# Attention with a gated feed-forward: row maxima made eight couples ahead of their scores in place of one head pair ahead

## The chip, the core and the metric

One core of a Trainium2 chip. The metric is the device time of one execution in microseconds (us); lower is better. Engines are named as in the profile: PE is TensorE (matmuls; PEld is its weight load), DVE is VectorE, ACT is ScalarE, POOL is GpSimd, SP is the engine whose queue issues most of the DMAs.

## The reference

Four sequences of 1024 tokens with 128 features, 16 heads of 64, in fp32. Cut to what matters:

```python
q, k, v = (split_heads(x @ w) for w in (w_q, w_k, w_v))
attn = softmax(einsum('bnqd,bnkd->bnqk', q, k) * 64 ** -0.5)
o = einsum('bnqk,bnkd->bnqd', attn, v)
y = layernorm(merge_heads(o) @ w_proj + b_proj + x) * ln_gamma + ln_beta
x = layernorm(x + y)
h = silu(x @ wg.T) * (x @ wu.T)
out = layernorm(x + h @ wd.T)
```

The softmax subtracts the row maximum before the exponential. The change concerns how early that maximum is made.

## The kernel before, in words

The work is cut into 32 head pairs (4 sequences by 8 pairs of heads), number p from 0 to 31; n is p + 1, q is p - 1, r is p - 2. For each pair, 16 score tiles are made: step = 0 to 15, of 128 keys by 512 queries for both heads at once. Steps 0 to 7 belong to the first 512 queries (c = 0), 8 to 15 to the second (c = 1). Scores lie with keys on the partitions, so the maximum of a query is not at hand there. It is made from scores of its own: `max_tiles` (L764 on PE, L1006 on DVE) makes a "couple", 128 queries by 512 keys of both heads in one fp16 product, two matmuls (L780) into two PSUM banks, and DVE reduces it (L1008). There are 16 couples in a pair (MAXJ). `join_max` (L1011) joins them on DVE, `turn_max` (L784) turns the result on PE into a row (L786), `keep_max_rows` (L561) copies it from PSUM on ACT, and `place_max` (L387) moves it on SP's queue with one DMA per head into `m_tile`. A fifth product in `score` (L805), of ones and `m_tile`, then subtracts the maximum inside PSUM.

What a pair does on PE, in order (L881 to L910): the K and Q projections of pair n (L734), the output projection of pair r (L841), the V projection of n (L741), and then 16 steps. Each step makes one couple of pair **n**, the pair after, and one score tile of pair p: two and eight matmuls. Behind step 8 and step 15 stands a visit (`VISITS`, L224), in which the eight weighted sums of one c are made (`weigh`, L809, 32 fp32 matmuls of L822). So the steps run as nine and seven. In the second visit, ahead of `weigh` 11, stands `turn_max(n)`. Behind the first visit stands `spread_sum(q)` (L826), the denominators of the pair before. In front of the first pair all 16 couples of pair 0 are made alone, then the feed-forward weights are turned (`turn_ffn`, L726), then comes `turn_max`.

PSUM has eight banks. Banks 0 to 3 are the ring of two for the scores, which ACT empties with an exponential (L581). Banks 4 to 7 hold the couples, two at a time, and share bank 4 with `o_ps` (the weighted sums), bank 7 with `turned_ps`, banks 4 and 5 with the output projection (`late`). A couple may be made when the one two before it is reduced (L778).

Each engine works through a list in program order; they meet at semaphores. The lists touched:

- DVE in a pair: the low parts of K and Q (L1003, L997), `add_y(r)` (L1044), 16 reductions with `split_sum(q, 1)` (L1030), parts of the first layernorms in some pairs (L1134, L1144, L1151), all behind couple 8, and `invert(q)` (L1025) behind couple 12; then `join_max`, `split_sum(p, 0)`, `norm_o(q)` (L1039).
- POOL adds up the exponentials of a pair for the denominators: 14 adds (L474), seven for each c.
- ACT: 16 exponentials, `split_sum`, `keep_max_rows`, `keep_o`, `keep_sum`, and parts of layernorms.
- SP in a pair: weights (L354, L360), in one pair of eight the next sequence, `fetch_sums(q)` (L371), `spread_inverse(q)` (L379, L384), then `place_max(n)` (L395).

The last pair has no couples and no projections in before, and DVE and POOL share its adds: POOL takes head 0 of each, DVE head 1 (`last_pair`, L1095, L1110), with `split_sum(q, 1)`, `turn_low`, `invert(q)` and `norm_o(q)` set between DVE's adds. Behind it stand the eight groups of the feed-forward. Their first steps are `gate_up(0, 0)` and `spread_sum` of the last pair (L951), which waits for DVE's last `split_sum`.

Of the kernel before, what the change touches and what calls it, by code (L numbers as in the profile page):

```python
# [17 lines left out]
def attention_ffn_program(nc, x, w_q, w_k, w_v, w_proj, b_proj, ln_gamma, ln_beta, w_gate, w_up, w_down, out):  # L18
# [36 lines left out]
    MAXB = KT + 1  # L55
    assert D == 128 and S == 1024 and DH * 2 == 128 and PB == 8

    with ExitStack() as ctx:
# [280 lines left out]
        def _(sp):  # L339
# [59 lines left out]
            place_max(0)  # L399
            for p in range(PAIRS):  # L400
# [6 lines left out]
                if n < LAST and n % PB == PB - 1:  # L407
# [24 lines left out]
        def _(pool):  # L432
# [25 lines left out]
            def pair(p, behind, last):  # L458

                heads = slice(0, 1) if last else slice(0, 2)  # L460
                batch, step = prepare_step(p)
                for c in range(2):
                    tot = prob_sum[p.parity][:, c, heads, :]
                    for kt in range(1, KT):
                        done = c * ADDS + kt
                        pool.wait_ge(exped, p.times(STEPS, c * KT + kt + 1))
# [56 lines left out]
        def _(act):  # L523
# [37 lines left out]
            def keep_max_rows(n, first=False):  # L561
                act.wait_ge(m_turned, n.times(1, 1))
                if not first:

                    before = n.step(-1)
                    act.wait_ge(m_here[before.parity], before.second(32, 32))
                act.activation(max_rows[:, :], turned_ps[0:2 * KT, 0:128], ACT.Copy).then_inc(m_rows, 1)
# [16 lines left out]
            def keep_o(q, c, first):  # L584
# [3 lines left out]
                act.activation(o_raw[q.parity][:, c * GROUP:(c + 1) * GROUP], o_ps, ACT.Copy).then_inc(o_kept, 1)  # L588
# [34 lines left out]
            keep_max_rows(start, True)  # L623

            def pair(p, behind, last):
# [7 lines left out]
                for step in range(STEPS):  # L633
                    exp(p, step, first, last)
                    if step == 7 and behind:
                        split_sum(q, 1)
                    if step == STEPS - 1 and not last:
                        split_sum(p, 0)
                    if step == 8 and last:
                        turn_kept(0)  # L640
                    if step == 8 and prepared == 1:
                        apply(2 * batch, 0)
                        apply(2 * batch + 1, 0)
                    if step == 8 and prepared == 5:
# [6 lines left out]
                if not last:  # L651
                    keep_max_rows(n)
# [56 lines left out]
        def _(pe):  # L709
# [74 lines left out]
            def turn_max(n):  # L784
# [445 lines left out]
```

## Time and profile before

| | us |
|---|---|
| median of three runs | 1347.03 (1345.96 to 1350.56) |
| the profiled execution | 1346.13 |
| its span (first to last instruction) | 1344.3 |
| granted TensorE clock, mean over the span | 0.988 of full |
| PE busy | 1293.8 (96%) |
| POOL busy | 1176.8 (88%) |
| DVE busy | 1058.5 (79%) |
| ACT busy | 814.2 (61%) |

How to read it: busy time is the time in which an engine had work; loads of weights (PEld) overlap PE. The span is what lies between the first and the last instruction, 1.83 us less than the execution's time. The busy share is a mean over three stages with different limits: the start up to the first scores (about 55 us), 31 pairs of about 38 us, and the last pair with the feed-forward. The chain that ended last is the work followed back from the last instruction, at each step to what released it. A line such as "48.71 3.99 PE L734 MATMUL ... x12 [0.48 <-DVE wu_split L1061]" reads: start, duration, engine, line, operation, what is written from what, how many were merged, and the idle time of the engine before it with what ended it.

### The profile page before, as it was taken

How to read it: one execution, taken by the hardware profiler on the slowest of the kernel's cores; microseconds unless marked ns; L12 is line 12 of the kernel's file. 1: busy time of each engine (PE TensorE's matmuls, PEld its weight loads, DVE VectorE, ACT ScalarE, POOL GpSimd, SP SyncE). 2: the span in 40 equal slices, each digit the busy share in tenths (PEclk: the TensorE clock that was granted, in tenths of full speed). 3: DMA queues.
4: the chain of work that ended last, by engine and by line, in shares of the span. 5: the costliest groups of instructions: out<-in, count | busy, mean ns of one | idle time of the engine just before them, and what ended most of it. 6: DMA issues, size and time to landing. Idle time of an engine off the chain costs nothing.

```text
span 1344.3 us, 23894 instructions
## 1 busy us (share of the span) xinstructions
PE 1293.8 (96%) x9529; PEld 559.7 (42%) x9529; DVE 1058.5 (79%) x1032; ACT 814.2 (61%) x943; POOL 1176.8 (88%) x538
## 2 busy tenths in 40 slices
PE   3799999999999999999999999999999999999987
PEld 2334434444444344444444344444444344443465
DVE  5867777778877798888778888878778888887764
ACT  3455566656655766566655766566556765575444
POOL 6299999999999999999999999999999999999542
PEclk9799999999999999999999999999999999999999
DMA  4000000010001000010000000011000100000101
GB/s 154 7 9 25 25 25 18 10 41 25 25 25 25 25 22 14 15 41 25 25 25 25 25 18 10 24 41 25 25 25 25 25 12 15 25 19 19 35 25 39
DMA packets 45038, 35.82 MB, mean 27 GB/s; under 512 B 22400, under 2 KB 39936, under 8 KB 44928
## 3 DMA queue, kind: packets, MB, share of 16 engines
q1 hardware_dynamic: 43120, 31.94, 8.7%
q10 hardware_dynamic: 1808, 2.36, 0.5%
q8 instruction: 76, 1.25, 0.4%
q14 instruction: 34, 0.28, 0.1%
HBM read 23.33 MB, written 2.36 MB: 19 GB/s over the span
## 4 chain that ended last, share of the span: by engine, by line
PE 91%; DVE 4%; ACT 2%; DMA 1%; POOL 1%; issue 1%; SPq 0%; ACTq 0%; POOLq 0%; DVEq 0%
PE ps L822 32%; PE ps L800 24%; PE ps L780 8%; PE ps L805 8%; PE ps L734 6%; PE ps L841 4%; PE ps L741 3%; PE ps L943 2%; DVE tile_max L1008 2%; PE ps L934 2%; PE ps L833 1%; DMA sum_t<-row_sum 1%; DMA x_tok<-in_L_attn_x_dram 1%; ACT probs L581 1%; POOL prob_sum L474 0%
## 5 line engine op out<-in xcount | busy, mean ns | idle before, releaser
L474 POOL TENSOR_TENSOR prob_sum<-prob_sum,probs 128x1024 f32<-128x1024 f32 (+1 forms) x384 | 973.8, 2536 | 55.1 <-POOL prob_sum L474 1.4
L1008 DVE TENSOR_REDUCE tile_max<-ps 128x2 f32<-128x1024 f32 x512 | 586.0, 1213 | 129.0 <-PE ps L780 127.8
L581 ACT ACTIVATE probs<-ps 128x1024 f32<-128x1024 f32 x512 | 524.0, 1024 | 59.3 <-PE ps L805 29.6
L822 PE MATMUL ps<-probs,v_slot 128*64 128x512 f32 x2048 | 455.0, 595 | 0.0
L822 PEld LDWEIGHTS ps<-probs,v_slot 128*64 128x64 f32 x2048 | 153.5, 137 | 263.4 <-issue 243.2
L780 PE MATMUL ps<-k_hi,q_hi 64*128 64x512 f16 x1024 | 197.3, 383 | 13.8 <-DVE tile_max L1008 13.5
L800 PE MATMUL ps<-q_hi,k_hi 64*128 64x512 f16 x1024 | 194.4, 376 | 1.2 <-ACT probs L581 0.9
L588 ACT ACTIVATE o_raw<-ps 128x512 f32<-128x512 f32 x64 | 38.2, 597 | 259.8 <-PE ps L822 259.8
L800 PE MATMUL ps<-q_lo,k_hi 64*128 64x512 f16 x1024 | 194.2, 376 | 0.0
L800 PE MATMUL ps<-q_hi,k_lo 64*128 64x512 f16 x1024 | 194.2, 376 | 0.0
L805 PE MATMUL ps<-m_tile,ones 64*128 64x512 f16 x1024 | 194.2, 376 | 0.0
L474 POOL TENSOR_TENSOR prob_sum<-probs 128x1024 f32<-128x1024 f32 (+1 forms) x64 | 149.5, 2335 | 37.6 <-ACT probs L581 37.5
L1030 DVE TENSOR_TENSOR sum_split<-prob_sum,sum_split 128x1024 f16<-128x1024 f32 x64 | 141.5, 2211 | 35.1 <-ACT sum_split L597 30.7
L1039 DVE TENSOR_TENSOR o_norm<-o_raw,row_inv 128x1024 f32<-128x1024 f32 x32 | 101.2, 3164 | 5.2 <-DMA row_inv<-inv_dram 5.0
L800 PEld LDWEIGHTS ps<-q_hi,k_hi 64*128 64x128 f16 x1024 | 49.3, 93 | 130.5 <-ACT probs L581 119.2
L780 PEld LDWEIGHTS ps<-k_hi,q_hi 64*128 64x128 f16 x1024 | 49.5, 94 | 94.6 <-DVE tile_max L1008 32.7
L734 PE MATMUL ps<-x_slot,w_slot 128*128 128x512 f16 x372 | 86.9, 384 | 0.5 <-DVE wu_split L1061 0.5
L1003 DVE SCALAR_TENSOR_TENSOR k_lo<-ps,k_hi 128x1024 f16<-128x1024 f32 x32 | 39.2, 1224 | 60.3 <-ACT k_hi L552 60.3
L805 PEld LDWEIGHTS ps<-m_tile,ones 64*128 64x128 f16 x1024 | 49.8, 94 | 60.7
L800 PEld LDWEIGHTS ps<-q_lo,k_hi 64*128 64x128 f16 x1024 | 49.8, 94 | 60.7
L558 ACT ACTIVATE v_slot<-ps 128x1024 f32<-128x1024 f32 x32 | 32.8, 1024 | 67.0 <-PE ps L741 67.0
L597 ACT ACTIVATE sum_split<-prob_sum 128x1024 f16<-128x1024 f32 x64 | 67.1, 1048 | 6.0 <-issue 6.0
(90 smaller groups left out, 894.8 us busy)
## 6 DMA issues: line engine op xcount, KB each, us to landing
row_inv<-inv_dram SPq DMA_DIRECT2D x64, 256.0 KB, 3.8
w_slot<-w_split SPq DMA_DIRECT2D x31, 192.0 KB, 2.2
x_tok<-in_L_attn_x_dram SPq DMA_DIRECT2D x4, 512.0 KB, 13.8
x_slot<-x_split SPq DMA_DIRECT2D x4, 512.0 KB, 3.2
wp_slot<-in_L_attn_w_proj_dram SPq DMA_DIRECT2D x32, 64.0 KB, 2.1
sum_t<-row_sum SPq DMA_DIRECT2D x128, 2.0 KB, 1.8
out_dram<-x_split SPq DMA_DIRECT2D x8, 256.0 KB, 2.3
m_tile<-max_rows SPq DMA_DIRECT2D x64, 2.0 KB
```

Source lines behind the costliest of these rows:

```text
L474: pool.tensor_tensor(tot, a, probs[:, kt, heads, :], ALU.add).then_inc(summed, 1)
L581: act.activation(probs[:, step % KT, :, :], ring_of(f"S{step}").rearrange("p (h n) -> p h n", h=2), ACT.Exp).then_inc(exped, 1)
L597: act.activation(sum_split[:, 0, c, :, :], prob_sum[q.parity][:, c, :, :], ACT.Copy).then_inc(sum_high, 1)
L734: mm = pe.matmul(dst[:, c * 512:(c + 1) * 512], w[:, wp, :], x_hl[:, xp, c * 512:(c + 1) * 512], start=t == 0, stop=t == 2)
L780: mm = pe.matmul(couple_of(m)[:, h * 512:(h + 1) * 512], q_hi[n.parity][ROWS[h], qt * 128:(qt + 1) * 128], k_hi[n.parity][ROWS[h], half * ...
L800: pe.matmul(dst[:, h * 512:(h + 1) * 512], k[s][ROWS[h], keys], q[s][ROWS[h], queries], start=t == 0, stop=False)
L805: mm = pe.matmul(dst[:, h * 512:(h + 1) * 512], ones[ROWS[h], :], m_tile[s][ROWS[h], queries], start=False, stop=True)
L822: mm = pe.matmul(o_ps[ROWS[h], :], v_slot[p.parity][:, kt, ROWS[h]], probs[:, kt, h, :], start=kt == 0, stop=kt == KT - 1)
L841: mm = pe.matmul(dst[:, t * D:(t + 1) * D], o_norm[:, t * 128:(t + 1) * 128], wp_slot[q.parity][:, :], start=True, stop=True)
L1008: dve.tensor_reduce(tile_max[:, m // 2::KT, m % 2], couple_of(m).rearrange("p (h n) -> p h n", h=2), AX_X, ALU.max).then_inc(row_max, 1)
L1030: dve.tensor_tensor(sum_split[:, 1, c, :, :], prob_sum[q.parity][:, c, :, :], sum_split[:, 0, c, :, :], ALU.subtract).then_inc(sum_low, 1)
L1039: dve.tensor_tensor(o_norm[:, :], o_raw[r.parity][:, :], row_inv[:, :], ALU.mult).then_inc(o_normed, 1)
```

## The change

The 16 couples of a pair become two halves of eight (HALF). In front of the first pair only the first eight couples of pair 0 are made. In a pair p, steps 0 to 7 make couples 8 to 15 of pair p itself, steps 8 to 15 make couples 0 to 7 of pair n. The first visit moves from behind step 8 to behind step 7, so that the steps run as eight and eight; what hung on step 8 on ACT and DVE hangs on step 7, `invert` on couple 11 of the list. Each half has its own join, turn, copy and place: `turn_max(p, 1)` ahead of `weigh` 3 in the first visit, `turn_max(n, 0)` ahead of `weigh` 11 in the second; `place_max(p, 1)` stands on SP ahead of `fetch_sums(p - 1)`. The sums of the two c lie in two banks (6 and 4), the turned maxima too (5 and 7). The last pair now has eight couples on steps 0 to 7; on DVE they stand ahead of the adds, with a join and `split_sum(q, 1)`, and POOL takes the first three adds (SHARED) for both heads.

```diff
@@ constants, PSUM
-        MAXB = KT + 1
+        HALF = KT
...
-        tile_max = sb("tile_max", [128, 2 * KT, 2], F32)
+        tile_max = [sb(f"tile_max{c}", [128, KT, 2], F32) for c in range(2)]
...
-        max_rows = sb("max_rows", [2 * KT, 128], F16)
+        max_rows = [sb(f"max_rows{c}", [KT, 128], F16) for c in range(2)]
...
-        o_ps = bank[4]
+        o_ps = (bank[6], bank[4])
...
-        turned_ps = bank[7]
+        turned_ps = (bank[5], bank[7])
...
-        VISITS = {8: range(0, 8), 15: range(8, 16)}
-        SPREAD_AT = 8
-        TURN_BEFORE = 11
-        RING_USERS = ["K", "Q", "V", "S0", "S1", "S2", "S3", "S4", "S5", "S6", "S7", "S8", "SPREAD", "S9", "S10", "S11",
+        VISITS = {7: range(0, 8), 15: range(8, 16)}
+        SPREAD_AT = 7
+        TURN_BEFORE = {3: 1, 11: 0}
+        RING_USERS = ["K", "Q", "V", "S0", "S1", "S2", "S3", "S4", "S5", "S6", "S7", "SPREAD", "S8", "S9", "S10", "S11",
...
-            return couple_ps[(m + 1 + (m >= MAXB)) % 2]
+            return couple_ps[(m + m // HALF) % 2]
+        SHARED = 3
@@ sync
-            def place_max(n):
-                sp.wait_ge(m_rows, n + 1)
+            def place_max(n, c):
+                sp.wait_ge(m_rows, 2 * n + c + 1)
...
-                    sp.dma_start(m_tile[n % 2][64 * h:64 * h + 1, :].rearrange("a (t n) -> a t n", n=128),
-                                 max_rows[KT * h:KT * (h + 1), :]).then_inc(m_here[n % 2], 16)
+                    sp.dma_start(m_tile[n % 2][64 * h:64 * h + 1, c * GROUP:(c + 1) * GROUP]
+                                 .rearrange("a (t n) -> a t n", n=128),
+                                 max_rows[c][KT // 2 * h:KT // 2 * (h + 1), :]).then_inc(m_here[n % 2], 16)
...
+                place_max(p, 1)
                 if p >= 1:
                     fetch_sums(p - 1)
                     spread_inverse(p - 1)
                 if n <= LAST:
-                    place_max(n)
+                    place_max(n, 0)
@@ gpsimd
+                        heads = slice(0, 1 if last and done > SHARED else 2)
@@ scalar
+                    if step == 7:
+                        keep_max_rows(p, 1)
...
-                    if step == 8:
+                    if step == SPREAD_AT:
                         keep_o(p, 0, behind < 2)
@@ tensor
                 if m == 0 and not first:
                     pe.wait_ge(q_high, n.times(1, 1))
                     pe.wait_ge(k_high, n.times(1, 1))
-                    pe.wait_ge(m_rows, n.times(1))
-                if m == 1 and not first and n.number != 1:
-                    pe.wait_ge(o_kept, n.times(2, -2))
-                if m == 1 and not first and n.number >= 3:
-                    pe.wait_ge(y_added, n.times(1, -2))
-                if m == MAXB + 1 and not first:
+                    pe.wait_ge(row_max, n.times(MAXJ))
+                if m == 1 and not first:
                     pe.wait_ge(o_kept, n.times(2, -1))
-                if m >= 2:
-                    pe.wait_ge(row_max, n.times(MAXJ, m if m == MAXB else m - 1))
+                    pe.wait_ge(m_rows, n.times(2))
+                if m == HALF:
+                    pe.wait_ge(row_max, n.times(MAXJ, HALF))
+                if m == HALF + 1:
+                    pe.wait_ge(m_rows, n.times(2, 1))
+                    if n.number >= 1:
+                        pe.wait_ge(o_kept, n.times(2))
+                    if n.number >= 2:
+                        pe.wait_ge(y_added, n.times(1, -1))
+                if m % HALF >= 2:
+                    pe.wait_ge(row_max, n.times(MAXJ, m - 1))
...
-                if step == 0:
-                    pe.wait_ge(m_here[s], p.second(32, 32))
+                if kt == 0:
+                    pe.wait_ge(m_here[s], p.second(64, 32 * (c + 1)))
...
-                if kt == 0 and not last:
-                    pe.wait_ge(row_max, p.step(1).times(MAXJ, MAXJ - 1 if c else MAXB - 1))
+                if kt == 0 and c == 0:
+                    pe.wait_ge(row_max, p.times(MAXJ, MAXJ - 1))
+                if kt == 0 and c == 1:
+                    pe.wait_ge(row_max, p.times(MAXJ, MAXJ if last else MAXJ + HALF - 1))
...
-            for m in range(MAXJ):
+            for m in range(HALF):
                 max_tiles(start, m, True)
...
                 for step in range(STEPS):
-                    if not last:
-                        max_tiles(n, step)
+                    if step < KT:
+                        max_tiles(p, HALF + step)
+                    elif not last:
+                        max_tiles(n, step - KT)
                     score(p, step, absent)
                     for old in VISITS.get(step, ()):
-                        if old == TURN_BEFORE and not last:
-                            turn_max(n)
+                        if old in TURN_BEFORE and not (last and old >= KT):
+                            turn_max((p, n)[old // KT], TURN_BEFORE[old])
                         weigh(p, old, behind == 0, last)
@@ vector
                 for m in range(MAXJ):
-                    max_tiles(n, m)
-                    if m == 8 and behind:
+                    max_tiles(p if m < HALF else n, (m + HALF) % MAXJ)
+                    if m == 7:
+                        join_max(p, 1)
+                    if m == 7 and behind:
                         split_sum(q, 1)
...
-                    if m == 12 and behind:
+                    if m == 11 and behind:
                         invert(q, behind == 1)
-                join_max(n)
+                join_max(n, 0)
                 split_sum(p, 0)
...
             def last_pair(p):
                 add_y(r, late)
+                for m in range(HALF, MAXJ):
+                    max_tiles(p, m)
+                join_max(p, 1)
+                split_sum(q, 1)
+                dve.sem_inc(summed_late, SHARED)
...
+                        if done <= SHARED:
+                            continue
+                        if done == SHARED + 1:
+                            dve.wait_ge(summed, p.times(2 * ADDS, SHARED))
...
-                        if done == 6:
-                            split_sum(q, 1)
```

## Rows read from the trace of the kernel before

**Rows 1.** busy time of each engine in one whole pair, with granted clock.

```profile
253.84:291.77 37.93, 37.93 (x287) 15.97 (x289) 29.71 (x25) 23.36 (x26) 35.49 (x15) 1.00 0.13 37
```

**Rows 2.** all engines in order of time, the start.

```profile
27.42 1.36 ACT L618 ACTIVATE probs<-probs 128x384 f32<-128x384 int32 x3
...
32.22 2.34 POOL L455 TENSOR_TENSOR x_tok<-x_tok,beta_all 128x1024 f32<-128x1024 f32 x1
...
35.41 0.61 PE L780 MATMUL ps<-k_hi,q_hi 64*128 64x512 f16 x2 [0.53 <-DVE tile_max L1008]
...
45.26 0.61 PE L780 MATMUL ps<-k_hi,q_hi 64*128 64x512 f16 x2 [0.52 <-DVE tile_max L1008]
...
45.80 2.19 PE L726 MATMUL ps<-ident,probs 128*128 128x128 f32 x9
...
48.71 3.99 PE L734 MATMUL ps<-x_slot,w_slot 128*128 128x512 f16 x12 [0.48 <-DVE wu_split L1061]
```

**Rows 3.** busy time and granted clock around the first K projection.

```profile
50.00:51.00 1.00, 1.00 (x4) 0.39 (x3) 0.00 (x0) 0.00 (x0) 0.00 (x0) 0.50 0.02 4
```

**Rows 4.** the chain that ended last, in order of time, one pair.

```profile
253.84 7.02 PE ps L822 x32
260.85 0.55 PE ps L833 x8
...
271.79 0.05 PE ps L786
```

**Rows 5.** PE's weight load, PE and DVE at the end of a second run, pair 6.

```profile
305.61 0.10 PEld L780 LDWEIGHTS ps<-k_hi,q_hi 64*128 64x128 f16 x2 [0.19 <-DVE tile_max L1008]
305.75 0.38 PE L780 MATMUL ps<-k_hi,q_hi 64*128 64x512 f16 x2
...
305.47 2.34 DVE L1008 TENSOR_REDUCE tile_max<-ps 128x2 f32<-128x1024 f32 x2
...
306.60 1.21 DVE L1008 TENSOR_REDUCE tile_max<-ps 128x2 f32<-128x1024 f32 x1
...
304.67 0.38 PE L780 MATMUL ps<-k_hi,q_hi 64*128 64x512 f16 x2
...
306.92 2.80 PE L822 MATMUL ps<-probs,v_slot 128*64 128x512 f32 x12
```

**Rows 6.** DVE in order of time, the tightest second run, pair 28.

```profile
1136.71 4.62 DVE L1008 TENSOR_REDUCE tile_max<-ps 128x2 f32<-128x1024 f32 x4 [1.25 <-PE ps L780]
```

**Rows 7.** PE and SP's queue at the turned maxima of pair 7; ACT, pair 30.

```profile
309.55 0.22 PE L786 MATMUL ps<-neg_ident,max 128*64 128x128 f16 x1
...
310.10 1.44 SPq L395 DMA_DIRECT2D m_tile<-max_rows  x2
...
1211.81 0.60 ACT L588 ACTIVATE o_raw<-ps 128x512 f32<-128x512 f32 x1 [1.87 <-PE ps L822]
```

**Rows 8.** the four small DMAs of the denominators, issue to landing.

```profile
DMA to landing us min/median/max: 1.7/1.8/3.7
```

**Rows 9.** the last pair in order of time: POOL, then DVE, ACT and PE.

```profile
1221.18 16.71 POOL L474 TENSOR_TENSOR prob_sum<-prob_sum,probs 128x1024 f32<-128x1024 f32 x6
...
1239.71 10.48 POOL L474 TENSOR_TENSOR prob_sum<-prob_sum,probs 128x512 f32<-128x512 f32 x6
...
1247.31 1.76 DVE L1110 TENSOR_TENSOR prob_sum<-prob_sum,probs 128x512 f32<-128x512 f32 x1
1250.21 0.69 DVE L1110 TENSOR_TENSOR prob_sum<-probs 128x512 f32<-128x512 f32 x1 [1.15 <-ACT probs L581]
...
1254.17 0.24 DVE L1025 RECIPROCAL inv_t<-sum_t 128x16 f32<-128x16 f32 x1
...
1260.89 2.04 DVE L1039 TENSOR_TENSOR o_norm<-o_raw,row_inv 128x1024 f32<-128x1024 f32 x1 [1.59 <-DMA row_inv<-inv_dram]
...
1249.15 7.50 ACT L581 ACTIVATE probs<-ps 128x1024 f32<-128x1024 f32 x7
...
1266.08 0.78 PE L833 MATMUL ps<-sum_split,ones 128*32 128x512 f16 x8 [2.07 <-DVE sum_split L1030]
```

More of the change, by code:

```diff
@@ L559, in keep_v, with keep_max_rows @@
                                scale=1 / W_SCALE).then_inc(v_kept, 1)
[L561 to L567, printed above, removed]
+            def keep_max_rows(n, c):
+                act.wait_ge(m_turned, 2 * n.number + c + 1)
+                if n.number:
+                    before = n.number - 1
+                    act.wait_ge(m_here[before % 2], before // 2 * 64 + 32 * (c + 1))
+                act.activation(max_rows[c][:, :], turned_ps[c][0:KT, 0:128], ACT.Copy).then_inc(m_rows, 1)
             def exp(p, step, first, last):
@@ L622, in _ @@
                                scale=1.0 if k == 2 else W_SCALE).then_inc(ffn_kept, 1)
-            keep_max_rows(start, True)
+            keep_max_rows(start, 0)
             def pair(p, behind, last):
@@ L636, in pair @@
                         split_sum(q, 1)
+                    if step == 7:
+                        keep_max_rows(p, 1)
                     if step == STEPS - 1 and not last:
                         split_sum(p, 0)
[L639 removed]
+                    if step == SPREAD_AT and last:
                         turn_kept(0)
[L641 removed]
+                    if step == SPREAD_AT and prepared == 1:
                         apply(2 * batch, 0)
                         apply(2 * batch + 1, 0)
[L644 removed]
+                    if step == SPREAD_AT and prepared == 5:
                         apply(2 * batch, 1)
                         apply(2 * batch + 1, 1)
[L647 removed]
+                    if step == SPREAD_AT:
                         keep_o(p, 0, behind < 2)
@@ L782, in max_tiles, with turn_max @@
                 mm.then_inc(max_scores, 1)
-            def turn_max(n):
-                pe.wait_ge(m_joined, n.times(1, 1))
-                pe.matmul(turned_ps[0:64, 0:128], max16[:, :], neg_ident[:, :], start=True, stop=True)\
+            def turn_max(n, c):
+                pe.wait_ge(m_joined, n.times(2, c + 1))
+                pe.matmul(turned_ps[c][0:64, 0:128], max16[:, :], neg_ident[:, :], start=True, stop=True)\
                   .then_inc(m_turned, 1)
@@ L814, in weigh @@
                     pe.wait_ge(v_kept, p.times(1, 1))
-                if kt == 0 and not (first and c == 0):
-                    pe.wait_ge(o_kept, p.times(2, c))
-                if kt == 0 and c == 0 and last:
-                    pe.wait_ge(y_added, p.times(1, -1))
-                if kt == 0 and not last:
-                    pe.wait_ge(row_max, p.step(1).times(MAXJ, MAXJ - 1 if c else MAXB - 1))
+                if kt == 0 and c == 0:
+                    pe.wait_ge(row_max, p.times(MAXJ, MAXJ - 1))
+                if kt == 0 and c == 1:
+                    pe.wait_ge(row_max, p.times(MAXJ, MAXJ if last else MAXJ + HALF - 1))
                 for h in range(2):
-                    mm = pe.matmul(o_ps[ROWS[h], :], v_slot[p.parity][:, kt, ROWS[h]], probs[:, kt, h, :],
+                    mm = pe.matmul(o_ps[c][ROWS[h], :], v_slot[p.parity][:, kt, ROWS[h]], probs[:, kt, h, :],
                                    start=kt == 0, stop=kt == KT - 1)
@@ L874, in _ @@
                 turn_ffn(k)
-            turn_max(start)
+            turn_max(start, 0)
             pe.wait_ge(ffn_kept, 3)
@@ L892, in pair @@
                     pe.wait_ge(o_kept, p.times(2))
-                    pe.wait_ge(row_max, n.times(MAXJ))
+                    pe.wait_ge(m_rows, p.times(2, 1))
                     project_o(r, late)
@@ L1006, in max_tiles, with join_max @@
             def max_tiles(n, m):
+                at = m % HALF
                 dve.wait_ge(max_scores, n.times(MAXJ, m + 1))
-                dve.tensor_reduce(tile_max[:, m // 2::KT, m % 2], couple_of(m).rearrange("p (h n) -> p h n", h=2), AX_X,
-                                  ALU.max).then_inc(row_max, 1)
-            def join_max(n, first=False):
-                dve.wait_ge(row_max, n.times(MAXJ, MAXJ))
+                dve.tensor_reduce(tile_max[m // HALF][:, at // 2::KT // 2, at % 2],
+                                  couple_of(m).rearrange("p (h n) -> p h n", h=2), AX_X, ALU.max).then_inc(row_max, 1)
+            def join_max(n, c, first=False):
+                dve.wait_ge(row_max, n.times(MAXJ, HALF * (c + 1)))
                 if first:
@@ L1016, in join_max @@
                 else:
-                    dve.wait_ge(m_turned, n.times(1))
-                dve.tensor_reduce(max16[:, 0:2 * KT], tile_max[:, :, :], AX_X, ALU.max).then_inc(m_joined, 1)
+                    dve.wait_ge(m_turned, n.times(2, c))
+                dve.tensor_reduce(max16[:, 0:KT], tile_max[c][:, :, :], AX_X, ALU.max).then_inc(m_joined, 1)
             def invert(q, first=False):
@@ L1053, in _ @@
             part_k(start, side)
-            for m in range(MAXJ):
+            for m in range(HALF):
                 max_tiles(start, m)
@@ L1057, in _ @@
                     split_x(2 + m // 2)
-            join_max(start, True)
+            join_max(start, 0, True)
             for k, w_t in enumerate((wg_split, wu_split)):
```

19 lines of the change are left out of this document (9 added, 10 removed).

## The prediction, made before the changed kernel was run

> **What bounds the kernel now.** I read the busy time of a whole pair first. In 37.93 us PE is busy for 37.93, at the full clock, DVE for 29.71, POOL for 35.49, ACT for 23.36 [rows 1]. The chain of waits says the same: in the middle of the run it goes from one PE instruction to the next. So a pair is worth what PE has to do in it, and a change of order inside a pair can bring nothing, unless PE waits somewhere. It can only lose.
>
> Then the two ends, in order of time. In the start PE is mostly idle. The couples of pair 0 come at the pace of DVE's reductions: the eighth starts at 35.41, the sixteenth at 45.26, each after an idle PE that ended with DVE, and 0.54 us behind the last one the feed-forward weights are turned, at 45.80 [rows 2]. The first projection of the loop starts at 48.71, at half the clock (0.50) [rows 2, 3]. At the other end, in the last pair, PE waited 2.07 us for DVE's last denominators before the spread at 1266.08 [rows 9]. What comes after that is mostly PE's and moves with it.
>
> The sum below is against the profiled execution, 1346.13 us (span 1344.3 and 1.83 around it), 0.90 under the median of 1347.03.
>
> **The start: minus 9.85 us.** Eight of sixteen couples leave it. The first eight keep their banks and waits in effect, so the eighth still starts at 35.41, and the turning of the weights follows at 35.41 + 0.54 = 35.95 in place of 45.80: 9.85 earlier [rows 2]. What else could hold it is done: ACT's casts of those weights end at 28.78, POOL's last add on the inputs at 34.56 [rows 2]. The join stands in the same distance behind the last reduction as before. The clock was half before the turning and is half after it; if it rises later, in relation, by 3 us, that costs at most 1.5; sooner gives as much back. I take 0.
>
> **The eight couples come back in the last pair.** Every other pair still makes sixteen. Their PE work, eight times 0.22, lies beside a wait: the exponentials ended at 1256.65 [rows 9], the last of them began with the second visit, about 1255.6, the visit takes 7.02, so it was over 3.5 us before the spread. That covers them, and 0.3 more by which couple 9 may wait for `add_y(r)`, which in this pair has no V projection in front. On DVE they stand ahead of the adds, and that is not covered. POOL finishes the adds of pair 30 at 1221.18 + 16.71 = 1237.89 [rows 9]. Before, it then made seven half-wide adds of 1.75 (10.48 by 6), done at 1250.19. Now it makes three full ones and four half ones. A full one costs between 2.34 (a lone one, [rows 2]) and 2.79 (16.71 by 6, beside DVE [rows 9]); DVE's reductions run beside them, so I take the middle, 2.57. That gives 1237.89 + 7.7 + 7.0 = 1252.6, 2.4 later. DVE's adds 4 to 7 begin with POOL's fourth and run beside the other four. Its seventh ended at 1249.07, 1.1 before POOL's, and the eighth waited for an exponential until 1250.21 [rows 9]. Now the seventh ends between 1251.5 (again 1.1 before) and 1252.6 (together); I take 1252.2 for the start of the eighth: plus 2.0. The inversion (1254.17), the transfer through DRAM and the normalisation 6.7 us behind it (1260.89), add 14, the split and the spread (1266.08) follow one another, so all of them move by 2.0. Lower end 0.8, if only the exponential holds: it is now the second of its run, 1.08 later, behind a first run of eight steps at DVE's pace of 1.13, some 0.3 shorter than nine at 1.08. Upper end 3.5: full adds at 2.79 (0.7 more), half ones that cost what both engines' adds cost alone, 0.69 + 1.17 (0.4 more), and the later start of the two above.
>
> A DVE add takes 1.76 beside POOL's and 0.69 without [rows 9]: the two block each other. The Trainium skill (SBUF — State Buffer, section "Who interferes with whom") says that a VectorE instruction with two SBUF inputs and a GpSimd instruction that reads SBUF exclude each other for their whole length, while a reduction never contends. By that rule a pair of half adds is 0.69 and half of 2.34, 1.86 in place of 1.75, four of them 0.4 more, and the sum below would be 1340.3 in place of 1339.9. The row agrees that they exclude each other; that reductions leave POOL alone is not shown beside full adds here.
>
> **Turns: plus 1.6.** Each pair has a second turn inside the first visit, 32 more. One adds 0.05 to the chain [rows 4]; its own duration of 0.22 [rows 7] is the upper end (7.0 in all), nothing the lower. The chain decides: 32 x 0.05 = 1.6. Of what goes with it, DVE's 32 joins, ACT's 32 copies and SP's 64 transfers lie in the visit, where these engines wait. On ACT the copy stands ahead of `keep_o`, `keep_sum` and exponential 8, of which the first two wait for the end of the visit and the third is wanted by no one before it. In six pairs parts of a layernorm stand there too; in one of them ACT then idled 1.87 before `keep_o` [rows 7], of which the earlier end of the visit takes 1.08 and the copy some 0.2; on SP it is ahead of `fetch_sums`, which waits for sums that come behind the visit. PE's turn waits for the join, which DVE reaches within about 1 us of the visit's start; the turn comes 2.6 in.
>
> **Runs of eight and eight: 0.** PE makes a step in 1.08 (304.67 to 305.75), DVE a reduction in 1.13 (305.47 to 306.60), so DVE falls back by 0.05 in each step [rows 5]. In the second run, where the inversion costs it another 0.2, the seventh couple's load was already held until 305.61, while its matmul still came at 305.75, in step. A new eighth couple needs the reduction that ended at 306.68; its load comes at 306.74 and its matmul is due at 306.83. That fits by a hair. The visit behind it needs the reduction that ends at 307.81 and would start at 308.00. The first run gets shorter, so better. Ends for the cost: 0, and 0.19 + 0.05 a pair, if the held load were to hold the matmul. I take 0, since in the row it did not.
>
> DVE must be back for the second run 1.08 sooner. In the tightest pair it idled for 1.25 before it [rows 6]; its `split_sum` still starts behind the same ACT copy, so 0.17 is left. Everything ordinary has more.
>
> **The second half of the maxima** is needed at step 8. The visit takes 7.02 + 0.05, the spread 0.55 [rows 4], a couple and six products of the score about 1.0: 8.6 behind the visit's start. It is there: turn at 2.7, SP's issues 0.55 later (309.55 to 310.10), 1.44 for both [rows 7], landing 1.8 after issue by the nearest small transfers [rows 8]: 5.8 to 6.5, and with the longest landing, 3.7, at 8.4. Nothing waits.
>
> Sum: 1346.13 - 9.85 + 2.0 + 1.6 = 1339.9. Runs shown lie 0.9 higher at the median; with half of that, **1340.3**.
>
> **Rivals.**
>
> *The eighth couple of the second run stalls PE.* For it: DVE is the slower of the two in a run, and its lead is used up at the seventh couple [rows 5]. Against it: the matmul behind the held load came in step. At 0.24 in 30 pairs, 7.2: about 1347.5, no change.
>
> *The start does not move by what was taken out.* The first pair needs more than the couples: weights turned, cast and split, and a clock that has to come up [rows 2, 3]. A product takes a fifth of a step, 0.216, at the full clock. If the clock comes up only with the first scores, the twelve of K and Q take 5.2 in place of 3.99, 1.2 more, and V's about as much, 2.5 in all, and if a load or add held the turning by 2 more: 1344.8, no change. Against it: the work in between is the same, in the same order, and all of it was waiting on PE's couples.
>
> *The second maxima arrive late.* Step 8 of every pair now waits for a transfer started in the same visit. It decides if the landing takes longer than about 4.6 after issue. At 5.0 it costs 0.4 x 32 = 13, 1353: slower. Against it: the longest of the small transfers took 3.7, and the middle one 1.8 [rows 8]. The halves are two transfers of 1 KB each, smaller than those. For it: none of these landings is shown itself.
>
> **How the numbers follow.** Forecast 0.65, stall 0.16, start 0.08, late maxima 0.11. Two runs of this kernel can be told apart at about 0.3%, 4 us: faster is under 1343.0, slower over 1351.1. The forecast's own range is 1337.0 (last pair 0.8, turns 0.6, clock sooner) to 1343.0 (last pair 3.5, a small stall). To hold 8 in 10 it has to reach into the start's case and the stall's: 1337.0 to 1346.0. Faster 0.65, same 0.24 (stall and start), slower 0.11.
>
> **What would show it.** Right: the first K projection at about 38.9; pairs of 37.9 to 38.0; first visits of 7.07; no idle of PE before the second-run couples beyond a held load; no wait of step 8 for `m_tile`; the last spread at about 1266.08 - 9.85 + 1.6 + 2.0 = 1259.8, after an idle PE of some 3 us. Wrong: PE idle "DVE tile_max" in each pair at the eighth couple; PE idle in step 8 ended by a DMA; a last spread later than 1262.

## The result and the profile after

The changed kernel takes 1343.14 us (median of 12 executions, 1339.39 to 1345.40). The kernel before, in 12 executions, takes 1350.11 (1345.51 to 1352.48), 3.1 more than the three shown ahead of the prediction. The ratio is 0.9959, 95% interval 0.9946 to 0.9972: 5.5 us faster, between 3.8 and 7.3. The twelve of before lie in two groups, five at 1345.5 to 1347.0 and seven at 1350.1 to 1352.5, which is why the medians differ by 7.0 and the ratio gives 5.5.

The profiled executions show almost nothing of this: 1345.40 us, span 1343.6, against a span of 1344.3. That of before is near the fast end of its twelve, that of after is the slowest of its twelve. So the two spans are cut into stretches that begin and end at the same work:

| stretch | before | after | difference |
| --- | --- | --- | --- |
| start of the span to the first couple | 25.78 | 30.94 | +5.16 |
| first couple to the first projection of the loop | 22.93 | 13.07 | -9.86 |
| from there to the output projection of pair 29 | 1179.48 | 1180.47 | +0.99 |
| from there to the last spread | 37.89 | 40.28 | +2.39 |
| last spread to the end of the span | 78.22 | 78.84 | +0.62 |

The first stretch holds nothing that the change touches. Without it the sum is -5.86, which agrees with the ratio. The profile of after, PE in order of time in the start:

```profile
14.54 2.72 PE L739 MATMUL ps<-x_split,w_split 128*128 128x512 f16 x6 [2.46 <-DVE x_split L1002]
...
21.62 2.72 PE L739 MATMUL ps<-x_split,w_split 128*128 128x512 f16 x6 [2.66 <-DVE q_lo L1007]
...
26.80 2.72 PE L746 MATMUL ps<-w_split,x_split 128*128 128x128 f16 x24 [0.76 <-DVE k_lo L1013]
...
30.94 0.60 PE L790 MATMUL ps<-k_hi,q_hi 64*128 64x512 f16 x4
...
40.58 0.61 PE L790 MATMUL ps<-k_hi,q_hi 64*128 64x512 f16 x2 [0.53 <-DVE tile_max L1019]
41.11 2.18 PE L731 MATMUL ps<-ident,probs 128*128 128x128 f32 x9
...
44.01 4.56 PE L739 MATMUL ps<-x_slot,w_slot 128*128 128x512 f16 x12 [0.47 <-DVE wu_split L1072]
49.18 1.51 PE L746 MATMUL ps<-w_slot,x_slot 128*128 128x128 f16 x24 [0.60 <-DVE k_lo L1013]
```

The eighth couple (40.58) is the last one ahead of the weights' turning (41.11), where before it was the sixteenth [rows 2]. The same view of before, for what lies ahead of the couples:

```profile
19.24 1.46 PE L734 MATMUL ps<-x_split,w_split 128*128 128x512 f16 x6 [1.55 <-DVE q_lo L997]
...
23.16 1.50 PE L741 MATMUL ps<-w_split,x_split 128*128 128x128 f16 x24 [1.59 <-DVE k_lo L1003]
...
25.78 0.60 PE L780 MATMUL ps<-k_hi,q_hi 64*128 64x512 f16 x4 [0.24 <-ACT v_slot L558]
```

K's six products that took 1.46 took 2.72 in after (21.62), and V's took 2.72 in place of 1.50: the same instructions at half the speed. Q's six, the first ones shown of after, took 2.72 in both.

A pair, in the chain of waits of after: start, time, what. It answers to [rows 4].

```profile
134.44 2.73 PE ps L830 x12
137.17 0.05 PE ps L796
137.22 4.29 PE ps L830 x20
141.51 0.55 PE ps L841 x8
```

The new turn costs the chain 0.05, and the visit 7.07 in place of 7.02. Ordinary pairs follow one another at 37.98 to 37.99, before at 37.93 to 37.94.

PE's and its weight load's waits in after: for what, us in total, times, the longest.

```profile
PE ps L790 <- DVE tile_max L1019: 7.8, 9, 1.9
PE ps L953 <- DVE w_split L1184: 5.8, 3, 4.0
PE ps L841 <- DVE sum_split L1041: 3.6, 1, 3.6
```

```profile
PEld ps L790 <- DVE tile_max L1019: 26.5, 72, 2.2
```

Of the 7.8, 6.4 lie in the start's couples; no wait for `m_tile` is in the list. What is left are three pairs in which the denominators landed late. One of them, DVE and then PE:

```profile
299.62 0.25 DVE L1036 RECIPROCAL inv_t<-sum_t 128x16 f32<-128x16 f32 x1 [0.64 <-DMA sum_t<-row_sum]
...
301.01 0.39 PE L790 MATMUL ps<-k_hi,q_hi 64*128 64x512 f16 x2 [0.43 <-DVE tile_max L1019]
```

DVE waits 0.64 for the DMA in the middle of its reductions, and PE for DVE: each of the three pairs is 0.63 to 0.76 longer than the others. Before has such pairs too (1.24, 0.81 and 0.44 longer).

The last pair in after, in order of time: POOL, DVE, ACT, PE. It answers to [rows 9].

```profile
1233.86 2.36 POOL L477 TENSOR_TENSOR prob_sum<-probs 128x1024 f32<-128x1024 f32 x1
1236.37 12.53 POOL L477 TENSOR_TENSOR prob_sum<-prob_sum,probs 128x1024 f32<-128x1024 f32 x6
1248.86 1.71 POOL L477 TENSOR_TENSOR prob_sum<-probs 128x512 f32<-128x512 f32 x1
1250.71 9.66 POOL L477 TENSOR_TENSOR prob_sum<-prob_sum,probs 128x512 f32<-128x512 f32 x6
...
1242.05 5.72 DVE L1132 TENSOR_TENSOR prob_sum<-prob_sum,probs 128x512 f32<-128x512 f32 x4 [2.24 <-POOL prob_sum L477]
1247.69 1.75 DVE L1132 TENSOR_TENSOR prob_sum<-probs 128x512 f32<-128x512 f32 x1
...
1252.72 0.24 DVE L1036 RECIPROCAL inv_t<-sum_t 128x16 f32<-128x16 f32 x1
...
1260.39 1.22 DVE L1050 TENSOR_TENSOR o_norm<-o_raw,row_inv 128x1024 f32<-128x1024 f32 x1 [2.55 <-DMA row_inv<-inv_dram]
...
1262.30 1.06 ACT L600 ACTIVATE sum_split<-prob_sum 128x1024 f16<-128x1024 f32 x1 [7.58 <-issue]
...
1264.76 0.61 PE L841 MATMUL ps<-sum_split,ones 128*32 128x512 f16 x8 [3.64 <-DVE sum_split L1041]
```

DVE waits 2.24 for POOL's third full add before it may begin with its own. Counted from the output projection of pair 29 (1228.19 and 1224.48), DVE's eighth add ends 2.25 later than before, the inversion starts 2.26 later, the normalization ends 2.39 later, and the spread begins 2.39 later. PE's idle time ahead of the spread went from 2.07 to 3.64. Two things end within 0.1 of each other here: the inversion's transfer, with the normalization waiting until 1260.39, and POOL's adds, which end at 1260.37. POOL's end counts because the normalization and POOL's adds hold each other up: in eight of the twelve profiles, before among them, the normalization ends 1.08 behind POOL's last add, whether it took 1.23 or 2.29. In after it is 1.24, and POOL's last add ends 2.24 later than before.

### The profile page after: what moved, and what is told of

Same layout as the page of the kernel before. It is cut to its first block, busy times and chain, and to the rows that moved or that the text cites. A ratio compares the mean times of both kernels' runs of the same rounds, so it can differ in the third digit from the quotient of the medians.

```text
span 1343.6 us, 24147 instructions
## 1 busy us (share of the span) xinstructions
PE 1297.6 (97%) x9561; PEld 576.9 (43%) x9561; DVE 1055.5 (79%) x1061; ACT 822.2 (61%) x975; POOL 1179.9 (88%) x538
## 3 DMA queue, kind: packets, MB, share of 16 engines
q10 hardware_dynamic: 1808, 2.36, 0.6%
HBM read 23.33 MB, written 2.36 MB: 19 GB/s over the span
## 4 chain that ended last, share of the span: by engine, by line
PE 88%; POOL 5%; DVE 3%; DMA 1%; ACT 1%; issue 1%; SPq 0%; POOLq 0%; ACTq 0%; DVEq 0%
PE ps L830 31%; PE ps L810 22%; PE ps L790 8%; PE ps L815 7%; PE ps L739 6%; POOL prob_sum L477 4%; PE ps L849 4%; PE ps L746 3%; PE ps L953 2%; PE ps L944 2%; PE ps L841 1%; DVE tile_max L1019 1%; DMA sum_t<-row_sum 1%; DMA x_tok<-in_L_attn_x_dram 1%; DVE w_split L995 0%
## 5 line engine op out<-in xcount | busy, mean ns | idle before, releaser
L830 PEld LDWEIGHTS ps<-probs,v_slot 128*64 128x64 f32 x2048 | 166.5, 137 | 242.7 <-issue 222.4
L1041 DVE TENSOR_TENSOR sum_split<-prob_sum,sum_split 128x1024 f16<-128x1024 f32 x64 | 136.9, 2140 | 62.9 <-ACT sum_split L600 62.9
L477 POOL TENSOR_TENSOR prob_sum<-probs 128x1024 f32<-128x1024 f32 x64 | 150.2, 2348 | 33.1 <-ACT probs L584 33.1
```

The source lines that it names most:

```text
L477: pool.tensor_tensor(tot, a, probs[:, kt, heads, :], ALU.add).then_inc(summed, 1)
L830: mm = pe.matmul(o_ps[c][ROWS[h], :], v_slot[p.parity][:, kt, ROWS[h]], probs[:, kt, h, :], start=kt == 0, stop=kt == KT - 1)
L1041: dve.tensor_tensor(sum_split[:, 1, c, :, :], prob_sum[q.parity][:, c, :, :], sum_split[:, 0, c, :, :], ALU.subtract).then_inc(sum_low, 1)
```

## The experiments

Their profiles are compared by the stretches of the table, because the start and the end of an execution vary with work that no experiment touches.

**1. The start alone.** The kernel before, with eight couples in front; those of pair 0 that are left over are dropped.

```diff
-            for m in range(MAXJ):
+            for m in range(KT):
                 max_tiles(start, m, True)
```

> The kernel before with one part of the change alone: only eight couples ahead of the first pair. Couples 8 to 15 of pair 0 are left out altogether (the maxima of its second 512 queries are taken as 0), so nothing has to come back in the last pair. Theory: the turning of the feed-forward weights follows the eighth couple by 0.54 us, so from the first couple to the first projection of the loop it takes 13.07 us in place of 22.93, and from the first couple to the last spread 1230.4 in place of 1240.30; ratio of times 0.9927, so more than the whole change gains (0.9959). Rival, the first pair is held by something else (weights, clock): less than half of the 9.85 arrives, 1235 or more to the last spread.

Measured in three rounds: 1339.92 against 1348.07, ratio 0.9926 (0.9898 to 0.9953). First couple to first projection 13.35, last pair 37.88, as before, ordinary pairs 37.93 to 37.94, as before. From the first couple to the last spread it takes 1231.66, 8.6 less than before; 1230.4 had been expected. So the gain is the start's. What the whole change gives back lies, by the profiles, in the loop and the last pair; its ratio is 0.0033 higher (4.4 us), but the two intervals meet. One row differs from the forecast:

```profile
42.29 5.28 PE L735 MATMUL ps<-x_slot,w_slot 128*128 128x512 f16 x12 [0.66 <-DVE wu_split L1067]
```

Here all twelve products of K and Q run at half the clock, 5.28 in place of 3.99 [rows 2], and the loop's first scores start 0.8 later behind them. In after it was 4.56; there the last ones ran faster, and the first couple of the loop stood 6.68 behind the first projection, as before (6.66).

**2. Two full adds of POOL in place of three.**

```diff
-        SHARED = 3
+        SHARED = 2
```

> The changed kernel, POOL taking two adds of the last pair for both heads in place of three. In the changed kernel the output projection of pair 29 starts 40.28 us before the last spread (37.89 in the kernel before). Theory, the full adds on POOL set when the shared adding begins (DVE idles 2.24 us for the third): about 39.1. Rival, DVE with its eight couples is the late one and every add handed back to it makes it later: 41 or more.

Measured: 40.79 from the projection of pair 29 to the spread, 0.51 later: not the theory's 39.1, and short of the rival's 41. DVE in order of time:

```profile
1237.65 8.46 DVE L1132 TENSOR_TENSOR prob_sum<-prob_sum,probs 128x512 f32<-128x512 f32 x5
...
1251.07 0.24 DVE L1036 RECIPROCAL inv_t<-sum_t 128x16 f32<-128x16 f32 x1
...
1258.81 1.23 DVE L1050 TENSOR_TENSOR o_norm<-o_raw,row_inv 128x1024 f32<-128x1024 f32 x1 [2.61 <-DMA row_inv<-inv_dram]
```

DVE no longer waits for POOL, but it makes one slow add more, so that its inversion comes at 28.68 behind the projection (1222.39) in place of 28.24. POOL was done 1.5 before the normalization even began, and it helped nothing: the wait for the transfer was left. That transfer was slow in this execution. From the issue of its write to DRAM to the issue of its read it took 2.81, and 2.97 in after, where seven of the other ten profiles show 1.59 to 1.60. With 1.6 the spread would come at about 39.6 by my estimate (1.2 less, from these rows). So this one profile does not settle the theory.

**3. The inversion behind the eighth add.**

```diff
                             turn_low(0)
-                        if done == 10:
                             invert(q)
```

> The changed kernel, with the inversion of the last pair but one moved on DVE from behind add 10 to behind the low half of the turned x (behind add 8), about 2.8 us sooner. Theory, the last add stands behind the normalisation, which waits 2.55 us for a transfer that begins with the inversion: the last spread comes 1.9 us sooner, when POOL's last add is over, 38.4 from the output projection of pair 29 in place of 40.28. Rival, POOL's adds alone decide (40.4% of the chain from 1195 us on is theirs): no change, 40.2 to 40.3.

Measured: 39.79, 0.49 earlier, where I had expected 1.9. Experiments 4, 6 and 8, which leave the order of the last pair alone, show 40.09 to 40.16, so the gain is 0.3 to 0.5. DVE, then ACT:

```profile
1254.73 2.29 DVE L1050 TENSOR_TENSOR o_norm<-o_raw,row_inv 128x1024 f32<-128x1024 f32 x1
1256.94 1.75 DVE L1132 TENSOR_TENSOR prob_sum<-prob_sum,probs 128x512 f32<-128x512 f32 x1
...
1258.77 1.06 ACT L600 ACTIVATE sum_split<-prob_sum 128x1024 f16<-128x1024 f32 x1 [7.10 <-POOL prob_sum L477]
```

The wait for the DMA is gone. But the normalization and DVE's last add now run beside POOL's adds and take 2.29 and 1.75, where they took 1.22 and 0.68, and POOL ends 36.70 behind the projection in place of 35.90. The row puts ACT's wait down to POOL, which was done at 1258.15; the split begins 0.08 behind DVE's last add (1258.69). So without the wait for the transfer, the adds of the two engines hold the spread.

**4. A turn doubled.** Each of the two turns of a pair is issued twice.

```diff
+                pe.matmul(turned_ps[c][0:64, 0:128], max16[:, :], neg_ident[:, :], start=True, stop=True)
                 pe.matmul(turned_ps[c][0:64, 0:128], max16[:, :], neg_ident[:, :], start=True, stop=True)\
```

> The changed kernel, with every turn of the maxima made twice, two more per pair. Theory, a turn adds 0.05 us to PE: the distance of the first visits grows from 37.98 to 38.08. Rival, a turn costs its own duration of 0.22: 38.4.

Measured: ordinary pairs 38.09 to 38.10, 0.11 more than after: 0.055 for a turn. Its own duration of 0.22 is hidden in the pipeline but for that.

**5. The second maxima wanted earlier.**

```diff
+                        if old == 5:
+                            pe.wait_ge(m_here[p.parity], p.second(64, 64))
                         weigh(p, old, behind == 0, last)
```

> The changed kernel, with PE's wait for the second half of the maxima moved from step 8 to ahead of the sixth weighted sum of the first visit, 4.4 us into it, so that the landing shows as an idle PE. Theory (the prediction's estimate, 5.8 to 6.5 us behind the visit's start): a stall of 1.4 to 2.1 in each of 32 pairs, the distance of first visits 39.4 to 40.1 in place of 37.98. Rival, the landing is late and was hidden by a hair: 42 or more. Rival, it lands long before: no stall, 38.0.

Measured: 1378.70. PE in order of time, a first visit, and then SP's queue:

```profile
292.07 2.79 PE L830 MATMUL ps<-probs,v_slot 128*64 128x512 f32 x12
294.70 0.22 PE L796 MATMUL ps<-neg_ident,max 128*64 128x128 f16 x1
294.70 1.93 PE L830 MATMUL ps<-probs,v_slot 128*64 128x512 f32 x8
297.66 2.79 PE L830 MATMUL ps<-probs,v_slot 128*64 128x512 f32 x12 [1.02 <-DMA m_tile<-max_rows]
...
295.24 1.33 SPq L396 DMA_DIRECT2D m_tile<-max_rows  x2
```

PE goes on at 297.66, 5.6 behind the visit's start and 2.4 behind the first issue. So the landing, which none of the rows of before showed, is just ahead of the forecast's 5.8 to 6.5, and 3.0 ahead of the 8.6 at which the change needs it. Ordinary pairs take 39.07 to 39.09, 1.1 more (1.4 to 2.1 expected): a wait put where the transfer is not hidden costs 35 us. That is what the third rival would have looked like.

**6. The inversion twice in each pair,** to see how much room DVE has in the second run.

```diff
                         invert(q, behind == 1)
+                        dve.reciprocal(inv_more[:, :, :], sum_t[:, :, :])
```

> The changed kernel, with a second reciprocal of 0.24 us (into a tile that nobody reads) behind the inversion in the second run of each pair. Theory, the eighth couple fits by 0.0 to 0.1 us: of 0.24 about 0.15 to 0.2 shows, the distance of first visits 38.13 to 38.2. Rival, DVE has room in the second run: 37.98.

Measured: ordinary pairs 38.01 to 38.03, 0.035 more. 0.24 more of DVE's work costs PE a seventh of it, so about 0.2 was still free where the forecast had written "by a hair". This execution also shows the start of before in the changed code: its first couple came at 25.52.

**7. The last pair's eight couples left out;** its second maxima are those of the pair before.

```diff
-                    if step < KT:
+                    if step < KT and not last:
                         max_tiles(p, HALF + step)
```

> The changed kernel without the eight couples of the last pair (their products and reductions are left out; the maxima of its second 512 queries are made from those of the pair before), all else as it is, POOL's three full adds too. Theory, the loss in the last pair is the adds, not the couples: from the output projection of pair 29 to the last spread 39.7 to 40.3 in place of 40.28. Rival, the couples on PE and DVE are the loss: 37.9, as in the kernel before.

Measured: 40.02, only 0.26 earlier (0.1 against experiments 4, 6 and 8), and DVE still waits 2.25 for POOL:

```profile
1238.42 5.71 DVE L1131 TENSOR_TENSOR prob_sum<-prob_sum,probs 128x512 f32<-128x512 f32 x4 [2.25 <-POOL prob_sum L477]
```

So what the last pair loses is the new division of the adds, made to leave DVE time for the couples, and not the couples themselves.

**8. PE kept at work in the start.** Idle products into a free bank: sixteen ahead of the inputs, and two or three behind couples 3 to 7.

```diff
+            pe.wait_ge(padded, 2)
+            warm(7, 16)
             turn_x(0)
...
                 max_tiles(start, m, True)
+                if m >= 3:
+                    pe.wait_ge(x_low, 3)
+                    warm(0, 3 if m == 3 else 2)
```

> The changed kernel, with idle products on PE at the start: 16 of 512 columns before the inputs arrive, and two or three behind couples 3 to 7, into banks that nobody reads. Theory, the two groups of times of both kernels (about 1346 and 1351 before, 1340 and 1345 after) differ by when the clock rises in the start: with PE busy from 2 us on, the times fall into the lower group or below it, 1336 to 1340, and the first couple comes at 25 us or sooner in every profile; the K and Q projections of the loop, 4.56 us in the profile of after, take 2.6. Rival, the inputs' transfers make the difference (the first landed 0.86 us later): the times spread as before, 1339 to 1346.

Measured in five rounds: 1338.64 (1337.72 to 1344.58) against 1348.97, ratio 0.9932 (0.9915 to 0.9949); this interval and the whole change's still meet. PE in order of time, in an execution of 1341.73:

```profile
21.27 2.72 PE L739 MATMUL ps<-x_split,w_split 128*128 128x512 f16 x6 [3.21 <-DVE q_lo L1017]
...
29.07 0.61 PE L790 MATMUL ps<-k_hi,q_hi 64*128 64x512 f16 x4 [0.24 <-ACT v_slot L561]
...
39.47 1.15 PE L731 MATMUL ps<-ident,probs 128*128 128x128 f32 x9
...
42.15 2.75 PE L739 MATMUL ps<-x_slot,w_slot 128*128 128x512 f16 x12 [0.73 <-DVE wu_split L1082]
```

Behind the couples it did what was expected: the weights' turning in 1.15 in place of 2.18, K and Q in 2.75 in place of 4.56. Ahead of them it did not: the first couple came at 29.07, not at 25, with products at half speed again (experiment 10, with the same start, had it at 26.01). In this stretch PE waits for DVE, whose two splits of the weights took 6.58 here, 6.04 in after, 4.51 in before, while POOL was adding to the inputs.

**9. Experiments 2 and 3 at once.**

> Both single edits on the last pair at once: GpSimd keeps two full adds of the last pair in place of three, and the inversion stands behind the eighth add. Theory (two ends lie within half a microsecond of each other, the way over inversion, transfer and normalization and the end of GpSimd's adds, so that each edit alone leaves the other in charge): GpSimd's adds end 35.0 to 35.4 us behind the output projection of pair 29 (34.94 with two full adds alone, 36.70 with the early inversion alone), VectorE waits for no transfer ahead of the normalization, and the spread begins 38.1 to 38.7 behind that projection, against 40.28 in the changed kernel, 40.79 and 39.79 with the edits one by one. Rival (the pieces share one limit that neither edit touches, such as the exponentials or the SBUF port): 39.6 to 40.3.

Measured: 39.16, 1.12 earlier than after; between the two forecasts. POOL ended 34.93 behind the projection, just ahead of the 35.0 to 35.4 expected, and no DMA was waited for. DVE:

```profile
1256.67 2.29 DVE L1050 TENSOR_TENSOR o_norm<-o_raw,row_inv 128x1024 f32<-128x1024 f32 x1
1258.88 0.68 DVE L1132 TENSOR_TENSOR prob_sum<-prob_sum,probs 128x512 f32<-128x512 f32 x1
```

What I had not counted: the normalization now runs beside POOL's adds and takes 2.29 in place of 1.22, and it stands ahead of DVE's last add. The two edits together gain 1.12, where the single results (+0.51 and -0.49) add up to nothing: with the early inversion the transfer is there ahead of time, and what POOL no longer adds then counts. The normalization ends 1.08 behind POOL's last add, as before.

**10. All three edits, 2, 3 and 8.**

> The changed kernel with the idle products at the start, two full adds of GpSimd in the last pair and the inversion behind the eighth add. Theory: the gains of the start and of the last pair add, so 1.5 to 2.0 us below the kernel with the idle products alone (1338.6 median): 1336.6 to 1337.4, ratio to the kernel before 0.991 to 0.9925. Rival (the tail's clock falls with its idle time, so what the last pair gains is part of a spread that the tail already has): no more than 0.5 us below it, 1338 and more.

Measured in five rounds: 1339.17 (1336.19 to 1340.18), ratio 0.9932 (0.9916 to 0.9947): no better than experiment 8. The last pair did get shorter, 39.15 in place of 40.15. The stretch behind the spread got longer by as much, 79.2 in place of 78.1. PE's wait there, which is in the profile of experiment 9 as well and not in that of 8:

```profile
1274.72 2.50 PE L963 MATMUL ps<-wd_t,w_split 128*128 128x128 f32 x20 [1.16 <-DVE w_split L1193]
```

and DVE ahead of it:

```profile
1270.34 1.23 DVE L1060 TENSOR_TENSOR o_norm<-o_raw,row_inv 128x1024 f32<-128x1024 f32 x1 [2.27 <-DMA row_inv<-inv_dram]
```

PE ran the output projection behind the spread at full speed (2.05 for sixteen products, 3.13 in experiment 8), as in experiments 1 and 9, and reached the second group of L963's products before DVE had made their input. Experiment 1 shows such a wait too (0.79). The shorter idle time ahead of the spread does not explain the speed alone: before and experiment 1 both idled 2.07 there, and the sixteen took 3.48 and 2.05. DVE was held by the next inversion's trip through DRAM, which starts from the spread itself. So the gain became a new wait. The rival had the right time for a reason that it had not named: in experiment 10 the products behind the spread took 0.36 less than in 8, and PE idled 1.5 more.

## Why the prediction was right, and where not

*What bounds the kernel, and the main term.* Right. The stretch from the first couple to the first projection lost 9.86 (9.85 foreseen). Experiment 1, with the start alone, gains no less than the whole change.

*The clock behind the turning, taken as 0.* In after 0.02 by the chain (6.68 against 6.66), though K and Q took 4.56 in place of 3.99. In experiment 1 it cost 0.8. So the part of the second rival that spoke of the clock can occur, and it stays below its 2.5.

*The last pair.* +2.39 for 2.0, and two errors nearly cancel in it. POOL's seven adds of the first half ended 2.42 later, 2.4 foreseen: the three full adds took 8.17 where 7.7 stood (from 1233.86 to 1242.03), the four half ones 6.70 where 7.0 stood (from 1242.16), and POOL began on them 0.3 sooner. The mis-sized term is DVE's eighth add. It was to begin 2.0 later and to take 0.69; it began 1.19 later and took 1.75, since it now runs beside POOL's, and so it ended 2.25 later.

The third full add, beside DVE's split of two SBUF inputs, took 3.15. The first two took 2.36 and 2.37, the first of them wholly beside DVE's reductions; that is as much as a lone one (2.34), and as without the reductions in experiment 7 (2.36). That bears out the rule cited from the Trainium skill (SBUF — State Buffer, "Who interferes with whom"): reductions do not contend, instructions of two SBUF inputs do. By its working four half adds would have taken 1.86 each; they took 1.68, and 1.75 stood in the sum, so there the row was the better guide.

The forecast also led the delay to the spread over the inversion and its transfer alone. By eight of the twelve profiles it is POOL's last add that the normalization, and with it the spread, follows; the transfer decides where it lands later than that (after, by 0.02, and experiment 2).

*Turns.* 0.055 each, foreseen 0.05. From the first projection of the loop to pair 29's output projection +0.99 in place of 1.6, since the late denominators cost before 0.6 more in this pair of executions.

*Runs of eight and eight, 0.* Right in the ordinary pair: the first rival (7.2 us) did not occur. Experiment 6 puts the room at 0.2. Where the denominators land late, couples do stall: 0.6 to 0.8 in three pairs, in the range of what such pairs cost before.

*The second maxima.* No wait; about 3.0 to spare (experiment 5).

*The marks named ahead.* The first projection came at 44.01 and not at 38.9, and the last spread at 1264.76, where later than 1262 was to mean wrong. Both marks were absolute times, and 5.16 of each lies ahead of the first couple. Counted from that, the spread comes 1233.82 later, before 1240.30: -6.48, with -6.25 foreseen; 0.6 of it are the late denominators, which no term foresaw. The failed step is here: the forecast treated the stretch in front of the couples as fixed, because one profile showed one value. In twelve profiles the first couple lies between 25.52 and 30.94. The time of 1340.3 was 2.8 too low for a similar reason: the level of before was taken from three executions and a profile at the low end of what twelve show. The difference was -5.8 to the profile and -6.7 to the median of three; measured, -5.5 by the ratio. The forecast had called faster what is under 1343.0; 1343.14 lies just over it, because that line was drawn from the low level. Drawn by the same 0.3% from the twelve, it is 1346.1.

What sets that stretch can be followed part of the way. DVE and POOL in the start, after and then before:

```profile
14.31 6.04 DVE L995 SCALAR_TENSOR_TENSOR w_split<-probs,w_split 128x1024 f16<-128x1024 f32 x2
13.62 2.35 POOL L453 TENSOR_TENSOR y_tok<-x_tok,b_all 128x1024 f32<-128x1024 f32 x1 [11.22 <-DMA beta_all<-in_L_attn_ln_beta_dram]
...
13.45 4.51 DVE L985 SCALAR_TENSOR_TENSOR w_split<-probs,w_split 128x1024 f16<-128x1024 f32 x2
13.73 3.15 POOL L450 TENSOR_TENSOR y_tok<-x_tok,b_all 128x1024 f32<-128x1024 f32 x1 [11.33 <-DMA beta_all<-in_L_attn_ln_beta_dram]
```

In three profiles (before, experiments 6 and 10) the first of the two splits of the weights that DVE makes there begins ahead of POOL's first add; the two then take 4.50 to 4.51, and the first couple comes at 25.52 to 26.01. In the other nine the add begins first; the splits end 6.72 to 6.73 behind its start, and the first couple comes at 28.38 to 30.94. So which of the two engines gets its input first makes two kinds of start. Along the chain, 1.52 of the 5.16 are these splits, 0.86 the first transfer of the inputs, 1.26 and 1.21 the products of K and V at half speed, and 0.31 the turning of inputs behind them. Slow products and long splits need not go together: K's six took 1.46 in experiment 5 with long splits, and 2.72 in experiment 10 with short ones.

Open: why the products ran at half speed there, and whether the two kinds of start also part the executions that have no profile.

## What to carry to other kernels

Take out of the start what waits for the slowest engine there, and price what comes back at the end by the order of adds and waits that must be rearranged for it, not by the moved work alone. Where an idle stretch ends with a wait, look for the second way that ends just before it: an edit of one brings only the distance to the other. Give marks as distances between pieces of work, not as times from the start of the span, and look at several executions before you take a stretch as fixed: a race of two engines can give it two lengths.

## What the runs showed of the hardware

The column of the granted clock does not tell everything in the start. In after, by stretch (columns as in [rows 1]):

```profile
10.00:34.00 24.00, 16.13 (x76) 10.79 (x76) 13.29 (x9) 10.07 (x12) 19.80 (x8) 1.00 0.41 121
34.00:41.00 7.00, 2.42 (x10) 0.42 (x8) 7.00 (x7) 0.00 (x0) 0.64 (x1) 0.50 0.00 0
```

The first row reads 1.00 (2.4 GHz), yet in it six products took 2.72, as they do in the loop's first projection at 0.50 (1.2 GHz). The times of the same instructions in two profiles are the surer sign.

All profiles have 398 matmuls behind the spread, and PE idles 14.6 us there in nine of twelve. In these nine the length of that stretch (78.0 to 80.0) follows how long the products took: 63.4 us of PE at a mean clock of 0.94, in experiment 3, to 65.4 at 0.88, in experiment 4. That is up to 2.1 us between executions which no edit explains.
